# Expert tiles with fixed owners, the first two gathered by matmul, in three mixture-of-experts layers

**Trace summary.** The page is one execution under the profiler, slowest core; times in us unless marked ns, Lnnn a source line. Parts: engine busy times, 40 slices in busy tenths (PEclk is TensorE's granted clock), DMA queues, the critical chain, the costliest instruction groups (busy, mean ns, idle before and its releaser), DMA issues. The chain is left out here.

```text
span 711.3 us, 15951 instructions
## 1 busy us (share of the span) xinstructions
PE 648.9 (91%) x5587; PEld 562.6 (79%) x5590; DVE 391.9 (55%) x1091; ACT 335.9 (47%) x937; POOL 238.6 (34%) x311
## 2 busy tenths in 40 slices
PE   7998899986999999997998899989889999968997
PEld 5677686775999999995688799985667777757996
DVE  4675647655465444446976256665553454155555
ACT  3776647761445345341962465517413344334441
POOL 4145202443344342124412567411002011126761
PEclk9999999999999999998985899999995799569999
DMA  6910000862100111024901311120001000011123
GB/s 196 349 44 1 1 2 0 304 245 70 47 25 23 24 24 23 9 70 184 367 4 30 94 47 49 36 65 1 1 2 60 3 3 3 1 31 38 51 47 100
DMA packets 31218, 47.54 MB, mean 67 GB/s; under 512 B 7731, under 2 KB 16835, under 8 KB 30883
## 3 DMA queue, kind: packets, MB, share of 16 engines
q1 hardware_dynamic: 25698, 36.35, 14.9%
q0 software_dynamic: 4032, 8.31, 4.8%
q10 hardware_dynamic: 1408, 1.84, 0.7%
HBM read 37.48 MB, written 8.99 MB: 65 GB/s over the span
## 5 line engine op out<-in xcount | busy, mean ns | idle before, releaser
L1555 ACT ACTIVATE experts_act<-experts_ps,experts_b 128x128 f32<-128x128 f32 x184 | 52.6, 368 | 74.1 <-PE experts_ps L1493 53.2
L1493 PE MATMUL experts_ps<-experts_act,experts_own 128*128 128x128 f32 x736 | 86.9, 277 | 0.0
L1493 PEld LDWEIGHTS experts_ps<-experts_act,experts_own 128*128 128x128 f32 x736 | 85.1, 194 | 0.0
L1712 PE MATMUL gated_ps_in<-gated_slots_t,gated_own 128*128 128x128 f32 x552 | 73.2, 284 | 1.6 <-DVE gated_slots_t L1812 1.1
L1712 PEld LDWEIGHTS gated_ps_in<-gated_slots_t,gated_own 128*128 128x128 f32 x552 | 66.7, 195 | 5.7 <-DVE gated_slots_t L1812 2.5
L1587 DVE COPY experts_own<-experts_w 128x2048 f32 x23 | 28.2, 1225 | 56.3 <-PE experts_ps L1493 56.3
L1402 POOL DMA_INDIRECT gated_slots<-ffn_tokens,keep_ffn_token x46 | 44.6, 969 | 22.9 <-issue 20.1
L1390 POOL DMA_INDIRECT ffn_results<-experts_results,keep_ffn_row x21 | 24.0, 1141 | 82.5 <-DVE experts_results L1600 82.5
L1794 ACT ACTIVATE gated_gated<-gated_ps_in 128x512 f32<-128x512 f32 (+1 forms) x46 | 22.5, 490 | 58.9 <-PE gated_ps_in L1712 58.9
L1786 ACT ACTIVATE gated_own<-experts_w_in 128x1024 f32 (+1 forms) x46 | 38.7, 843 | 23.7 <-POOLq L41 9.5
L793 POOL TENSOR_TENSOR attention_e<-attention_e,core_inverse 128x1024 f32<-128x1024 f32 x16 | 31.5, 1968 | 54.1 <-DVE core_inverse L974 54.1
(11 more groups left out here) (585 smaller groups left out, 1501.8 us busy)
## 6 DMA issues: line engine op xcount, KB each, us to landing
experts_w<-in_L_ffn_W SPq DMA_DIRECT2D x1, 8192.0 KB, 24.8
experts_w_in<-in_gated_in SPq DMA_DIRECT2D x1, 4096.0 KB, 12.7
experts_w<-in_L_ffn_W SPq DMA_DIRECT2D x1, 2048.0 KB, 11.7
experts_w_out<-in_gated_out SPq DMA_DIRECT2D x1, 2048.0 KB, 17.5
combine_mine<-ffn_results SPq DMA_DIRECT2D x6, 256.0 KB, 4.1
combine_mine<-ffn_results ACTq DMA_DIRECT2D x6, 256.0 KB, 4.3
ffn_results<-ffn_xt SPq DMA_DIRECT2D x4, 256.0 KB, 10.3
experts_w_in<-in_L_ffn_gate_w SPq DMA_DIRECT2D x1, 1024.0 KB, 19.1
```

Source lines behind the costliest of these rows:

```text
L1493: mm = pe.matmul(ps_2[u][:, c * P:(c + 1) * P], own2[:, u, k, c * P:(c + 1) * P], act1[:, u, k, :], start=(k == 0), stop=(k == chunks - 1))
L1555: act.activation(to[:, u, c, :], source[u][:, c * P:(c + 1) * P], ACT.Gelu, bias=bias[:, bass.ds(e * chunks + c, 1)]).then_inc(done, 1)
L1712: mm = pe.matmul(ps_in[:, j % 2, c * P:(c + 1) * P], own[:, j % 2, c, :], slots_t[:, j % 2, :], start=True, stop=True)
```

**Timings so far.**

| | value |
|---|---|
| time, median of 3 runs (lowest, highest) | 692.12 us (691.75, 693.79) |
| the profiled execution: its span | 711.3 us |
| TensorE busy | 648.9 us (91%) |
| VectorE busy | 391.9 us (55%) |
| ScalarE busy | 335.9 us (47%) |
| GpSimd busy | 238.6 us (34%) |
| DMA, mean | 67 GB/s |

**Task.**

```python
# layer 1: both chosen experts weigh the same
h = gelu(x_e @ W1[e]); h = gelu(h @ W2[e]); y = h @ W3[e]          # 128 -> 512 -> 512 -> 128
# layer 2: softmax over the two best logits
y = (silu(x_e @ gate[e]) * (x_e @ up[e])) @ down[e]                # 128 -> 2*512 -> 128
# layer 3: the same, 128 -> 2*256 -> 128
```

**Modification.**

- Tile e belongs to expert e for e from 0 to 7. An expert's tokens beyond its first 128 go to tiles 8 to 22. The expert of tiles 0 to 7 is a constant; their matmuls read the weights where the load put them, without the copy. `expert_of` and `row_of` are finished in the experts' block (`finish_list`), for tiles 8 to 22 and for all tiles.
- Tile 0 (expert 0) is gathered in the route stage by eight matmuls with a one-hot matrix of tokens by slots, made by ScalarE (tiles of tokens 0 to 3) and by GpSimd and ScalarE (4 to 7). Its product is the transposed tile. Tile 1's matrix is made by VectorE at the start of the experts' block. In layers 2 and 3, GpSimd still gathers both for their weights, behind tiles 2 and 3; in layer 1 it doesn't.
- In layers 2 and 3 the two weights come from tanh of half the gap of the logits in place of exp, add, power and three products, and their store is waited for by GpSimd ahead of its gathers, not by the block.
- The 14 matmuls that nobody reads at the start of each experts' block are gone. The normalised rows, the one-hot matrix and the gathered slots now share a buffer that stays in place over the blocks.

```diff
 # Route.number (VectorE)
+        dve.scalar_tensor_tensor(out=self.early_place.rearrange("p e t -> p t e"), in0=counts[:, :, 0:EARLY], scalar=CENTRE,
+                                 in1=self.any_chosen[:, :, 0:EARLY], op0=ALU.add, op1=ALU.mult)\
+            .then_inc(self.sem["early_placed"], 1)
...
+        steps.add(dve.scalar_tensor_tensor(out=self.lifted, in0=counts, scalar=CENTRE,
+                                           in1=keep.iota_tiles[:, None, 0:EXPERTS].to_broadcast([P, NT, EXPERTS]), op0=ALU.add,
+                                           op1=ALU.add))
...
+        then(dve.scalar_tensor_tensor(out=self.beyond, in0=counts, scalar=float(P),
+                                      in1=self.base[:, None, :].to_broadcast([P, NT, EXPERTS]), op0=ALU.is_ge, op1=ALU.mult))
...
-        then(dve.scalar_tensor_tensor(out=self.spare_row, in0=order, scalar=0.0, in1=keep.spare[:], op0=ALU.is_equal,
-                                      op1=ALU.mult))
-        steps.add(dve.tensor_tensor(routes.row_of[:], self.spare_row, order, ALU.add))
 # Route, new
+    def part_early(self, pool):
+
+        pool.wait_ge(self.sem["early_placed"], 1)
+        pool.tensor_tensor(self.ahead.marks[:, 4:NT, :], self.keep.route_tables.place[:, None, :].to_broadcast([P, NT - 4, P]),
+                           self.early_place[:, 0, 4:NT, None].to_broadcast([P, NT - 4, P]), ALU.subtract)\
+            .then_inc(self.sem["early_marked"], 1)
+
+    def mark_early(self, act):
+
+        marks, marked = self.ahead.marks, self.sem["early_marked"]
+        act.wait_ge(self.sem["early_placed"], 1)
+        for t in range(4):
+            act.activation(marks[:, t, :], self.keep.route_tables.place[:], ACT.Abs, scale=-1.0,
+                           bias=self.early_place[:, 0, t:t + 1]).then_inc(marked, 1)
+        act.wait_ge(marked, 5)
+        act.activation(marks[:, 4:NT, :], marks[:, 4:NT, :], ACT.Abs).then_inc(marked, 1)
+        for half in range(2):
+            act.wait_ge(marked, 6)
+            of = marks[:, 4 * half:4 * half + 4, :]
+            act.activation(of, of, ACT.Relu, scale=-2.0, bias=self.used[:, EXPERTS:EXPERTS + 1]).then_inc(marked, 1)
...
+    def keep_early(self, act):
+        act.wait_ge(self.sem["order_made"], 2)
+        act.activation(self.ahead.turned, self.early[:, 0:P], ACT.Copy).then_inc(self.sem["early_marked"], 1)
+        act.wait_ge(self.sem["order_ready"], CHOSEN + 1)
+        act.activation(self.ahead.order, self.order[:, 0:TILES], ACT.Copy).then_inc(self.sem["early_marked"], 1)
 # Route.sync
             sp.dma_start(routes.tokens[:, D:D + 2].rearrange("(p t) d -> p t d", p=P), routes.slot_weight[:])\
-                .then_inc(sem["tokens_stored"], 16)
+                .then_inc(self.keep.weights_stored, 16)
 # Route.raise_gap
-            act.activation(self.grown, self.gap_scaled, ACT.Exp).then_inc(self.sem["exp_done"], 1)
+            act.activation(self.lead, self.gap_scaled, ACT.Tanh, scale=-0.5).then_inc(self.sem["lead_made"], 1)
 # new functions
+def gather_early(pe, ahead, to, tiles):
+
+    for t in tiles:
+        mm = pe.matmul(to, ahead.xn[:, t, :], ahead.marks[:, t, :], start=(t == 0), stop=(t == NT - 1))
+    return mm
+
+
+def mark_second(dve, keep, ahead, marked):
+
+    dve.tensor_tensor(ahead.marks, keep.route_tables.place[:, None, :].to_broadcast([P, NT, P]),
+                      ahead.early_place[:, 1, :, None].to_broadcast([P, NT, P]), ALU.is_equal).then_inc(marked, 1)
 # gelu_experts, TensorE
-                idle_matmuls(pe, keep, ps_y, 14)
-                turn_slots(0, 0, 0, True)
+                pe.wait_ge(w.loaded, 80)
                 layer1(0, 0, True)
-                turn_slots(1, 1, 0)
-                turn_slots(2, 2, 0)
+                pe.wait_ge(sem["second_marked"], 1)
+                gather_early(pe, ahead, ps_x[:, 0:P], range(NT)).then_inc(sem["turned"], 1)
 # gated_experts, TensorE
-                idle_matmuls(pe, keep, ps_y[:, 0], 14)
                 pe.wait_ge(loaded, loads)
-                e = expert_index(pe, routes, 0)
-                turn_slots(0)
+                e = expert_index(pe, routes, 0, sem["listed"])
                 up(0)
-                turn_slots(1)
+                pe.wait_ge(sem["second_marked"], 1)
+                gather_early(pe, ahead, ps_x[:, 1, 0:P], range(NT)).then_inc(sem["turned"], 1)
 # gated_experts, VectorE
+                mark_second(dve, keep, ahead, sem["second_marked"])
+                finish_list(dve, keep, routes, ahead, steps, sem["listed"])
...
-                late_distances()
-                keep_slots(0)
                 keep_slots(1)
                 multiply(0)
+                late_distances()
                 keep_slots(2)
```

More of the change, by code:

```diff
@@ L522, in latent_attention @@
         ps_outs = [ps_out] * (NT - 1) + [free[3]]
-        route = route_of(s, [v[:].rearrange("p t k -> p (t k)") for v in (xn_t, xn, q_t)],
+        route = route_of(s, [v[:].rearrange("p t k -> p (t k)") for v in (xn_t, q_t)],
                          (ps_more, free[0]), (free[1], free[2]), *turned)
@@ L689, in _ @@
                 route.raise_gap(act)
+                route.mark_early(act)
+                route.keep_early(act)
             @block.vector
@@ L1025, with one, __init__ @@
 RING = 8
+EARLY = 2
+def one(e):
+    return slice(e, e + 1) if type(e) is int else bass.ds(e, 1)
 class Routes:
-    def __init__(self, nc, s, name, placed, placed_in_earlier=(), weighed=True):
+    def __init__(self, nc, s, name, placed, earlier=(), weighed=True):
         def scatters(by_tensor, u, until=TILES):
             return 16 * len([j for j in range(u, until, RING) if j not in by_tensor])
-        self.gathers_before = [16 * len(placed_in_earlier) * len(range(u, TILES, RING)) for u in range(RING)]
+        placed_in_earlier = [route.placed for route in earlier]
+        self.gathers = range(0 if weighed else EARLY, TILES)
+        before = [sum(16 * len([j for j in route.gathers if j % RING == u]) for route in earlier) for u in range(RING)]
+        self.gathered_by = [before[j % RING] + 16 * len([i for i in self.gathers if i % RING == j % RING and i <= j])
+                            for j in range(TILES)]
         self.scatters_before = [sum(scatters(n, u) for n in placed_in_earlier) for u in range(RING)]
@@ L1118, in __init__ @@
         take = room.take
-        self.xt, self.xn = take("xt", [P, NT, P]), take("xn", [P, NT, D])
+        self.xt, self.xn = take("xt", [P, NT, P]), ahead.xn
         self.at_row = take("at_row", [P, CHOSEN * NT, P], F16)
@@ L1129, in __init__ @@
         self.spread, self.base = take("spread", [P, EXPERTS, EXPERTS + 1]), take("base", [P, EXPERTS])
+        self.beyond, self.lifted = take("beyond", [P, NT, EXPERTS]), take("lifted", [P, NT, EXPERTS])
+        self.early_place = ahead.early_place
         self.slot_of, self.picked = take("slot_of", [P, NT, EXPERTS]), take("picked", [P, CHOSEN, NT, EXPERTS])
@@ new lines, in gather_early @@
+    def gather_early(self, pe, half):
+        if not half:
+            pe.wait_ge(self.sem["xn_ready"], NT)
+            pe.wait_ge(self.sem["x_kept"], 4)
+        pe.wait_ge(self.sem["early_marked"], half + 7)
+        return gather_early(pe, self.ahead, self.early[:, 0:P], range(4 * half, 4 * half + 4))
+    def keep_early(self, act):
[3 more added lines that the diff above has]
+        act.activation(self.ahead.order, self.order[:, 0:TILES], ACT.Copy).then_inc(self.sem["early_marked"], 1)
@@ L1278, in weigh @@
[L1278 to L1285, removed]
@@ L1369, in number @@
-        steps.add(dve.tensor_copy(routes.expert_of[:], self.expert_f))
+        steps.add(dve.tensor_tensor(self.ahead.ends, self.base, self.used[:, 0:EXPERTS], ALU.add))
         dve.wait_ge(self.sem["order_made"], 1)
-        order = self.order[:, 0:TILES]
-        then(dve.tensor_scalar(self.row_i, order, -float(FIRST_ROW), 0.0, ALU.add, ALU.max))
+        dve.tensor_scalar(self.row_i, self.order[:, 0:TILES], -float(FIRST_ROW), 0.0, ALU.add, ALU.max)\
+            .then_inc(self.sem["order_ready"], 1)
@@ new lines, in gather_early, with finish_list @@
+def gather_early(pe, ahead, to, tiles):
[5 more added lines that the diff above has]
+                      ahead.early_place[:, 1, :, None].to_broadcast([P, NT, P]), ALU.is_equal).then_inc(marked, 1)
+def finish_list(dve, keep, routes, ahead, steps, listed):
+    tables = keep.route_tables
+    steps.add(dve.scalar_tensor_tensor(out=ahead.spare_row, in0=ahead.order, scalar=0.0, in1=keep.spare[:], op0=ALU.is_equal,
+                                       op1=ALU.mult))
+    steps.wait(dve)
+    steps.add(dve.tensor_tensor(ahead.past, tables.later[:],
+                                ahead.ends[:, None, 0:EXPERTS - 1].to_broadcast([P, TILES - EXPERTS, EXPERTS - 1]), ALU.is_ge))
+    dve.tensor_tensor(routes.row_of[:], ahead.spare_row, ahead.order, ALU.add).then_inc(listed, 1)
+    steps.wait(dve)
```

(49 more changed lines are left out.)

238 lines of the change are left out of this document (139 added, 99 removed).

**Outcome.** New time over old: 0.9864, so faster.

| | before | after |
|---|---|---|
| time, median of six runs (lowest, highest) | 692.95 us (691.17, 708.59) | 686.1 us (681.9, 696.42) |
| ratio after / before | | 0.9864, 95% interval 0.982 to 0.9909 |
| the profiled execution: its span | 711.3 us | 694.6 us |

The kernel became faster. The ratio leaves out the runs that were disturbed by a low clock; on the 692.12 us of before it means 9.4 us (6.3 to 12.5), or 682.7 us. The two profiled executions do not have the same granted clock outside the expert layers (the attention ahead of layer 3, which the change leaves alone, took 165.0 us at 0.82 before and 159.2 us at 0.88 after), so their difference of 16.7 us is not the gain. TensorE's granted clock takes two levels here: 1.00 is 2.4 GHz and 0.50 is 1.2 GHz.

What follows compares the result with a forecast made beforehand. TensorE was taken to bound the expert stages once they run, with the change touching their three starts. Gains of 6.0 + 3.7 + 4.5 = 14.2 us gave 678 us, range 673.5 to 684.5.

Steps and rivals of the forecast that it cites:

- TensorE waiting for its first gather: Start of all three expert layers: TensorE has no useful work until the first gathered tile is in.
- tile 2's gather: Layers 2 and 3: goes first; tiles 0 and 1 multiplied in the wait, layer 2's tile 2 matmuls beginning near 399.3.
- the store of the weights: Layer 3: the block's wait for this store, issued at 637.38, goes away, worth some 1.5 us.
- The spared copies of weights: Tiles 0 to 7: the copies ran beside TensorE, so sparing them gives nothing.
- Layer 1, predicted 6.0 us: First expert matmul starts with the block, about 171.5 to 171.8 instead of 178.00; route grows about 0.6 us; gain 6.0 us.
- a little longer: Expert starts: removed matmuls only filled waits, though TensorE's clock may stand low a little longer; no separate size given.
- Layer 2, predicted 3.7: Tile 2's matmuls begin near 399.3 instead of 403.27: about 4 us gained, less 0.3 for the longer route.
- Layer 3, predicted 4.5: Tile 2's matmuls start earlier, 3 us gained, and the block's wait for the weights' store goes, some 1.5 us.
- strongest way to the other side: All routes: list stalls, half clock through first tiles, 5 us a layer, delayed gathers; near 695 us; chance of slower 0.03.

**Why the prediction was right and where it was wrong.**

The prediction was a gain of 14.2 us, to 678 us. The measured ratio of 0.9864 is 9.4 us (6.3 to 12.5), to 682.7 us; the expert layers of the traces show 11.8. A layer is measured here from the start of its numbering, the VectorE steps that give each token its slot. Fillers are the matmuls that nobody reads.

**The main cause of the gain: TensorE multiplies the first two tiles before any gather has landed.** With both tiles gathered by DMA again and the 14 fillers of each layer put back beside them, the rest of the change kept, the three layers lost 9.3 of their 11.8 us. That kernel was timed at 1.011 of the time before, against 0.9864 for the whole change; part of that difference lies outside the layers and is not explained. With only tile 1 put back to DMA, the layers lost 7.2 us and the ratio was 0.9979.

Right:

- Each expert layer began with TensorE waiting for its first gather, and that was the place to gain. In layer 1 the first expert matmul moved from 14.7 to 8.5 us after the numbering began, and it no longer waits for a DMA.
- From then on tile 2's gather was to bound the start of layers 2 and 3. In layer 2 it does: TensorE waits 2.21 us for it.
- In layer 3 the block waited for the store of the weights. With nothing but the tanh weights put into the kernel before, the gap between the list and the block fell from 3.91 to 1.74 us there and from 1.02 to 0.31 in layer 2.
- The spared copies of weights were to give nothing, and gave little: without the two early tiles 2.5 us are left in the layers, and the tanh weights alone, put into the kernel before, give 2.3. It is not quite nothing. In layer 1, where tanh changes nothing, 1.3 us are left, and before the change TensorE stood idle there for 1.15 us behind a copy of weights on VectorE.

Wrong:

- **Layer 1, predicted 6.0 us, measured 4.0.** The step that failed took the start of the first matmul for the gain. The first matmul did come 6.2 us earlier, but the second stage of tile 0 only 3.4. TensorE works in order, and ahead of that stage stands the gathering product of tile 1, which was never put into the sum: eight float32 matmuls, 1.95 us at full clock, 3.62 here. Beside it the route grew by 1.1 us and not by 0.6: the first work of the block starts 8.5 us after the numbering began instead of 7.4. The list itself was ready only 0.1 us later; the rest is tile 0's last product and its copy, which end the route 0.9 us behind the list.
- **The clock, sized as "a little longer".** With the 14 fillers gone and a gap of 1.57 us (layer 1) and 2.03 us (layer 3) while semaphores are cleared, the granted clock stood at 0.50 for work that had just been moved forward: tile 0's first stage in layer 1, and tile 1's product in both layers. With a few fillers put back into these gaps it stayed at 1.00, layers 1 and 3 became 2.2 and 1.0 us shorter, and the ratio fell from 0.9864 to 0.9743. With them layer 1's gain is 6.2 us, close to the 6.0 predicted, but partly by luck: 0.95 us of it (and of the 4.0) is tile 0's second stage, which ran partly at half clock before and took 3.74 us in place of 4.69, and which the prediction did not count. The clock was the largest mis-sized term, 3.2 us in these two starts; the ratios differ by 8.4 us, of which only 4.9 are found in the layers. Fillers were judged by what they wait for, when their use was the clock of the work behind them.
- **Layer 2, predicted 3.7, measured 4.5, near only because two errors cancel.** The matmuls at 403.27 in the trace of the kernel before were taken for the third tile's; they are the second's, and the third's began at 406.16, so there was more to gain. Against that, tile 2's gather was taken at the 5.4 us of the old first gather and took 7.5. The down weights were loaded beside it, but they were so in the other two cases as well (5.4 us before, 5.6 with the filled gaps), so what made it longer stays open. The clock helped as well: before, tile 0's matmuls ran at half clock (3.68 us), after at full (2.02).
- **Layer 3, predicted 4.5, measured 3.3.** Here tile 2's gather did not bound the start, as had been said: TensorE went from its own work to tile 2's transpose without a wait, 6.0 us after the gather's issue. Tile 2's matmuls moved 2.8 us and not 4.5, with the product of tile 1 at half clock (3.30 us) and in TensorE's order ahead of them. The gap that the store held open was taken at 1.5 us; with the tanh weights alone it shrank by 2.2 us, but over the whole of layer 3 they kept 0.8.

The prediction's strongest way to the other side was that the making of the token matrix would stall the list, that the clock would stay at half through the first tiles, and that the time would end near 695 us. Only the second part came true: the half clock was there in layers 1 and 3, where it took back 3.2 us, but in layer 1 the list was ready only 0.1 us later and did not stall.

What stays open: why the kernel with both tiles gathered by DMA was timed slower than before although its three layers are 2.5 us shorter (its trace shows 3.4 us more ahead of layer 1, at a lower granted clock), and where 3.5 of the 8.4 us of the filled gaps lie. In both the granted clock of whole executions differs (0.938 to 0.956, and 0.970 to 0.974), but no run isolates what moved it.

**What to carry to other kernels.**

When a wait for a DMA is bridged with early work, follow TensorE's order to the next stage that the early work feeds, and cost every product that stands between; the start of the first matmul is not yet the gain. Bridge until the first gather has landed and not only for one tile: with tile 0 alone TensorE idled 4.26 us and layer 1 gained 0.1 us, with two it gained 4.0 us. Before deleting matmuls that nobody reads, look at the granted clock of what follows them; six or seven of them at each of two gaps of 1.6 and 2.0 us made these two layers 3.2 us shorter.

**What the runs showed of the hardware.**

- A gap of 1.57 or 2.03 us without matmuls was followed by a granted clock of 0.50 (at once in layer 1, about 1.8 us after the work resumed in layer 3), a gap of 0.70 us in layer 2 was not. In the kernel before, a gap of 1.66 us ahead of layer 1's first tile was followed by 0.96 for 3 us and then by 0.50 for 3 us.
- GpSimd and VectorE get in each other's way. A VectorE step of 72 elements with two inputs in SBUF took 0.23 us before and 0.73 us after in layer 1, where GpSimd's new subtraction (1.04 us) ran beside it; the step ended at 164.87, the subtraction at 164.79. In the kernel with both tiles gathered by DMA, which has no such subtraction, it took 0.23 us again. The Trainium skill, page "SBUF — State Buffer", section "SBUF: two separate sides", says that such a VectorE step and a GpSimd one that reads SBUF exclude each other for a whole instruction; the two ends agree.
- ScalarE's table load for gelu in layer 1 (1.28 us) starts only when its wait for TensorE ends, so it stands between tile 0's first and second stage (179.28 before, 174.14 after). In both kernels TensorE had other matmuls to run meanwhile, after the change the product of tile 1. With both tiles gathered by DMA and the weights not copied, it had not, and waited 0.92 us.
- From the issue of an indirect gather to the transpose that used it, layer 3 of the kernel before took at most 4.0 us (642.67 to 646.70), layer 2 of before 5.4, layer 2 of after 7.5, and layer 2 of the kernel with filled gaps 5.6. In the three of layer 2 the same load of weights ran beside it.
